# Moving the second scores of an attention unit behind the turned values and the next key projection

## The chip, the cores and the metric

The kernel runs on one core of a Trainium2 chip. The metric is the device time of one execution in microseconds (us); a profiled execution also gives a span, the time from its first to its last instruction. All times below are microseconds unless marked ns.

## The reference, cut to what matters

The input x is 64 sequences of 32 tokens with 512 features, 2048 tokens in all. Two blocks follow one another, each added to its input:

```
x = x + attn(cond(x))
x = x + ffn(cond2(x))
```

`cond` is an attention with 32 query heads and 8 key and value heads of width 128, rotary positions, a causal mask and a low-rank adapter chosen per sequence. `attn` is the second attention, the one that the change touches:

```
q, k, v = y @ w_q.T, y @ w_k.T, y @ w_v.T        # 32 heads of width 16
scores  = q @ k.T / sqrt(16)                     # within a sequence of 32 tokens
out     = softmax(scores) @ v
return out @ w_o.T
```

`cond2` and `ffn` are linear layers with routed low-rank experts (a router, the best two of eight, gates).

## The kernel before, in words

All matrices are held transposed, features over the 128 partitions and 512 tokens (a chunk, `c`) along the free axis. Every dense product in full precision is three matmuls of 128x512 (lines 433 to 435): each operand is split into a high part (ScalarE, line 724) and a low part (GpSimd, line 1375). A projection of 512 to 128 features is thus 12 such matmuls. Weights are streamed through three raw buffers into ten slots, in the order in which they are used; a slot is refilled as soon as its piece has been used for the last time, so ten pieces ahead.

The first attention takes 32 steps. The second attention takes 16 units, four per chunk (`u = 4c + hb`), each of eight heads. Because heads are 16 wide and scores are products of 32 rows, two heads share a 32-row group, and the scores of a unit come in two halves (`q` = 0 and 1: even and odd heads), called first and second scores here. A unit has these parts:

- TensorE (`unit`, line 634): the first scores (`scores2`, line 559; its matmuls are line 569) into the PSUM tile `att`; the values of the unit before (`values2`, line 573; matmuls on line 580), that is softmax times v, into four banks `pv0` to `pv3`; the second scores into `att` again; in some units a transpose of gates (`turn_gates`); the turned values (`turn`, transposes on line 470) of this unit's v; the key, query and value projections of the next unit (`proj2`: `sk`, `sq`, `sv`); and then work of the later layers of the chunks before, which depends on `c` and `hb`: for `hb` 0 the output projections, for 1 and 3 a router with its adapter's lower half, for 2 the first linear layer, for 1 and `c` over 1 also the last linear layer. Units 1 to 3 (`c` = 0) have no such work.
- ScalarE (`unit`, line 917): copies the scores out of `att` into `sT` (`scores_out2`, four copies), copies half of the attention output out of the `pv` banks into `o_f` (`attention_out2`, two copies), takes the exponent (line 810), makes the high part `o_hi` of the output (`attention_hi2`), copies the turned values out (`turned_values`, tile `v_t`), and splits weights.
- VectorE (`unit`, line 1286): copies the other half of the output (line 1201), transposes each half of the scores and subtracts the largest (`softmax_first2`, lines 1206, 1117, 1118), sums, divides and transposes back (`softmax_second2`, lines 1133 to 1136, tile `pT`), and copies the next unit's keys (line 1193, `k_f`) and queries (line 1188, `q_f`) out of their banks.
- GpSimd makes low parts; SyncE issues all transfers.

Two waits order the scores and two order the banks. Scores can't start before the scores ahead of them have been copied out of `att`:

```
                if u or q:
                    pe.wait_ge(s2_evac, u * 8 + q * 4)
```

The PSUM ring has four banks, given out in the order written by hand in `ring_order` (line 39); a name takes the next bank, and `opened` (line 441) waits until the name that had that bank before has been read. The four banks of `values2` are always 0 to 3, and the next name (the gates' transpose, or the turned values) takes bank 0 again. For a bank of `values2` the wait is for both engines that read all four of them:

```
                if name[0][:2] == "pv":
                    pe.wait_ge(o2_act, name[1] * 2 + 2)
                    pe.wait_ge(o2_dve, name[1] * 2 + 2)
```

The next unit's keys and queries overwrite `k_f` and `q_f`, which the second scores read; VectorE copies them only after its wait for the second scores' copies in `softmax_first2`.

Unit 0 has, in place of the values of a unit before it, the last output products of the first attention and then, behind its second scores, the adapter's upper half (`lora_o`), which VectorE adds to its sums (`add_b`, line 1102). In unit 2 ScalarE reloads the activations of the next chunk (`act_hi`) after the value projection of unit 3; its copies of the first scores of unit 3 come behind that.

Of the kernel before, what the change touches and what calls it, by code (L numbers as in the profile page):

```python
# [30 lines left out]
UNITS = CHUNKS * KC  # L31
# [130 lines left out]
def arrived(kind, c):  # L162
    return ITEM[kind, c, KC - 1] + 1
# [56 lines left out]
def build(nc, xT, pos, idx, idx_tile, mask, bias, consts, stream, outT, yT):  # L220
    with ExitStack() as ctx:
# [87 lines left out]
        def quarter(b):  # L309
            return slice(T * b, T * b + T)  # L310

        def tile(t):
            return slice(t * P, (t + 1) * P)
# [114 lines left out]
        def _(pe):  # L428
# [12 lines left out]
            def opened(name):  # L441

                assert next(order) == name, name
                if LAST[name] is not None:
                    taken(LAST[name])
                if name in PIECE_OF:
                    pe.wait_ge(lo_ok, ready(PIECE_OF[name]))
                return ring[USE[name][0]]

            def full(name, ins):  # L450
                ins.then_inc(ring_full[USE[name][0]], 1)
# [101 lines left out]
            def proj2(which, u):  # L553
                name, c = (which, u), u // KC
                out = opened(name)
                pe.wait_ge(lo_ok, arrived("y", c))
                full(name, block_of(out, name, (act_hi[0], act_lo[0])))

            def scores2(u, q):

                for which in ("sq", "sk"):
                    taken((which, u))
                if u or q:
                    pe.wait_ge(s2_evac, u * 8 + q * 4)
                else:
                    pe.wait_ge(o_ok, STEPS * 4)
                for t in range(TILES):
                    for r in range(GROUP):
                        ins = nc.tensor.matmul(att[:, r, tile(t)], k2_f[quarter(r), tile(t)],  # L569
                                               q2_f[quarter(r), q, tile(t)], start=True, stop=True)  # L570
                ins.then_inc(s2_full, 1)
# [62 lines left out]
            def unit(u):  # L634

                c, hb = divmod(u, KC)
                scores2(u, 0)
                if u == 0:
                    for which in ("ho", "y0", "y1", "y2", "y3"):
                        wo(which, STEPS - 1)  # L640
                else:
                    values2(u - 1)
                scores2(u, 1)
                if c > 1 and hb == 1:
                    turn_gates(1, c - 2)
                if c and hb == 2:
                    turn_gates(0, c - 1)
                if u == 0:
                    lora_o(CHUNKS - 1)
                taken(("sv", u))  # L650
                turn(("svT", u), lambda t: v_f[:, tile(t)])
                if u < UNITS - 1:
                    for which in ("sk", "sq", "sv"):
                        proj2(which, u + 1)
                if c and hb == 0:
                    for j in range(KC):
                        out2(j, c - 1)
                if c and hb in (1, 3):
                    logits(hb // 2, c - 1)
                    down(hb // 2, c - 1)  # L660
                    turn_logits(hb // 2, c - 1)
                if c and hb == 2:
                    for j in range(KC):
                        base(0, j, c - 1)
                        up(0, j, c - 1)
                if c > 1 and hb == 1:
                    for j in range(KC):
                        base(1, j, c - 2)
                        up(1, j, c - 2)
# [50 lines left out]
        def _(act):  # L720
# [78 lines left out]
            def scores_out2(u, q):  # L799
                act.wait_ge(s2_full, u * 2 + q + 1)  # L800
                if u or q:
                    act.wait_ge(sT2_free, u * 2 + q)
                for r in range(4):
                    src = att[quarter(r), :, :].rearrange("p g (a t) -> p a g t", a=TILES)
                    copy(sT2[quarter(r), :, :].rearrange("p (a g) t -> p a g t", a=TILES), src[:, :, :, quarter(r)])\
                        .then_inc(s2_evac, 1)
# [66 lines left out]
            def turned_values(u):  # L873
                out = full(("svT", u))
                if u == 0:
                    act.wait_ge(zeroed, 2)
                for q in range(2):
                    ins = copy(of_parity(v2_t[q], q), turned_of_parity(out, q))
                ins.then_inc(ring_free[USE["svT", u][0]], 1)
# [37 lines left out]
            def unit(u):  # L917
                c, hb = divmod(u, KC)
                scores_out2(u, 0)
                if u == 0:  # L920
                    for which in ("ho", "y0", "y1", "y2", "y3"):
                        refill(which, STEPS - 1)
                    hidden_o(CHUNKS - 1)
                else:
                    attention_out2(u - 1)
                exponent(soft2(u, 0), half(sc2, 0), HD2 ** -0.5)
                scores_out2(u, 1)
                if u:
                    attention_hi2(u - 1)
                if u == 0:  # L930
                    refill("b3", CHUNKS - 1)
                turned_values(u)
                if c > 1 and hb == 1:
                    hidden2(1, c - 2)
                if c and hb == 2:
                    hidden2(0, c - 1)
                exponent(soft2(u, 1), half(sc2, 1), HD2 ** -0.5)
                if u < UNITS - 1:
                    refill("sq", u + 1)
                    values_f("sv", u + 1)  # L940
                    refill("sv", u + 1)
                if c and hb == 0:
                    for j in range(KC):
                        residual_hi(j, c - 1)
                        refill(f"out{j}", c - 1)
                if c and hb in (1, 3):
                    logits_out(hb // 2, c - 1)
                    down_out(hb // 2, c - 1)
                if c and hb == 2:
                    for j in range(KC):  # L950
                        mid_out(j, c - 1)
                if c > 1 and hb == 1:
                    for j in range(KC):
                        refill(f"f{j}", c - 2)
                if c and hb in (1, 3):
                    route(hb // 2, c - 1)
# [55 lines left out]
        def _(dve):  # L1012
# [89 lines left out]
            def add_b(c):  # L1102
                for j in range(KC):
                    name = f"b{j}", c
                    free(name, tt(y_acc[:, j, :], full(name)[:, :], y_acc[:, j, :], ALU.add))
# [97 lines left out]
            def softmax_first2(u, q):  # L1203

                dve.wait_ge(s2_evac, u * 8 + q * 4 + 4)
                nc.vector.transpose(half(sc2, q), sT2[:, :, :]).then_inc(sT2_free, 1)
                dve.wait_ge(sT2_free, u * 2 + q + 1)
                less_largest(half(sc2, q))
# [77 lines left out]
            def unit(u, chain):  # L1286
                c, hb = divmod(u, KC)
                if u:
                    attention_out2(u - 1)
                softmax_first2(u, 0)  # L1290
                if u == 0:
                    for which in ("ho", "y0", "y1", "y2", "y3"):
                        add_y(which, STEPS - 1)
                        if which == "ho":
                            own_o(CHUNKS - 1)
                softmax_second2(u, 0)
                if c > 1 and hb == 1:
                    gated(1, c - 2)
                if c and hb == 2:
                    gated(0, c - 1)  # L1300
                softmax_first2(u, 1)
                if u == 0:
                    add_b(CHUNKS - 1)
                if u < UNITS - 1:
                    keys_out(u + 1)
                    queries_out(u + 1)
                softmax_second2(u, 1)
                if c and hb == 0:
                    for j in range(KC):
                        add_residual(j, c - 1)  # L1310
                if c and hb == 2:
                    for j in range(KC):
                        mid_lo(j, c - 1)
                if c and hb in (1, 3):
                    routed_logits(hb // 2, c - 1)
                if c > 1 and hb == 1:
                    for j in range(KC):
                        finish(j, c - 2)
                if c and hb in (1, 3):
                    routed(hb // 2, c - 1, chain)  # L1320
# [275 lines left out]
```

## Time and profile before

| what | value |
|---|---|
| median of 3 runs | 1856.25 us (1855.03 to 1857.85) |
| the profiled execution | 1856.18 us, its span 1854.4 us |
| busy: TensorE, VectorE, GpSimd, ScalarE | 94%, 68%, 55%, 44% of the span |
| mean granted TensorE clock | 0.98 of full speed |
| first and last second-attention scores | from 1345.3 us to 1753.8 us of the span |

The names of tiles leave out buffer numbers and suffix digits: `o_f` is `o2_f`, `sc` is `sc2`, and so on. PE is TensorE, PEld its weight loads, DVE VectorE, ACT ScalarE, POOL GpSimd. In the order of time a line gives the start, the duration, engine, line, operation, output<-inputs, shapes and the number of like instructions merged, and in brackets the idle time of the engine just before and what ended it. A merged line lasts from the first start to the last end. Matmuls are pipelined: the next one starts before the end given for the last.

### The profile page before, as it was taken

To read this page: it belongs to the slowest core of one execution; us is meant where nothing else is said; L and a number is where in the kernel's file an instruction comes from. 1 tells how busy PE (TensorE), PEld (TensorE's weight loads), DVE (VectorE), ACT (ScalarE), POOL (GpSimd) and SP (SyncE) were. 2 spreads that over 40 slices of the span, in tenths; PEclk is the share of its full clock that TensorE was granted. 3 is DMA by queue.
4 is the path that set the end of the run, shared out by engine and by line. 5 is a ranking of instruction groups with operands and counts; after the bars stand their busy time and mean duration, and the time that the engine had idled before them with its cause. 6 is when DMAs were issued, how large, how long until landed. Compare 5 with 4: busy or idle time off the path is not lost.

```text
span 1854.4 us, 27612 instructions
## 1 busy us (share of the span) xinstructions
PE 1745.0 (94%) x10656; PEld 1429.6 (77%) x10656; DVE 1258.9 (68%) x1854; ACT 808.3 (44%) x1400; POOL 1011.0 (55%) x726
## 2 busy tenths in 40 slices
PE   6789999999999999999999999999987988989887
PEld 4568888878888887888888788888775777777765
DVE  3797767677776767677676767777666667565632
ACT  4335444443444444344434434444455565454531
POOL 6546655665666566565656656565534544436340
PEclk9889999999999999999999999999998999999989
DMA  5223332333333233333323333332233222233311
GB/s 174 64 63 91 90 96 77 89 102 95 91 90 96 75 90 100 98 91 89 95 73 94 92 105 91 85 96 74 80 97 102 79 69 74 67 119 88 106 43 46
DMA packets 77746, 163.98 MB, mean 88 GB/s; under 512 B 8880, under 2 KB 9136, under 8 KB 76720
## 3 DMA queue, kind: packets, MB, share of 16 engines
q1 hardware_dynamic: 77616, 162.21, 29.4%
q8 instruction: 86, 1.41, 0.3%
q14 instruction: 44, 0.36, 0.1%
HBM read 153.78 MB, written 8.39 MB: 87 GB/s over the span
## 4 chain that ended last, share of the span: by engine, by line
PE 77%; DVE 11%; ACT 3%; POOL 3%; issue 3%; DMA 2%; POOLq 0%; DVEq 0%; SPq 0%; ACTq 0%
PE ring L433 23%; PE ring L434 22%; PE ring L435 22%; PE att L505 2%; POOL w_lo L1375 2%; PE att L433 2%; PE att L435 2%; PE att L434 2%; ACT sT L724 1%; PE ring L470 1%; DMA raw<-in_stream 1%; DVE sc L1135 1%; PE att L569 1%; DVE sc L1118 1%; PE ring L580 1%
## 5 line engine op out<-in xcount | busy, mean ns | idle before, releaser
L1375 POOL TENSOR_TENSOR w_lo<-raw,w_hi 128x512 fp32r<-128x512 f32 (+1 forms) x472 | 697.7, 1493 | 362.0 <-ACT w_hi L724 361.7
L433 PE MATMUL ring<-act_hi,w_hi 128*128 128x512 f32 x1200 | 478.8, 399 | 25.7 <-POOL w_lo L1375 17.1
L434 PE MATMUL ring<-act_hi,w_lo 128*128 128x512 f32 x1200 | 471.9, 393 | 0.0
L435 PE MATMUL ring<-act_lo,w_hi 128*128 128x512 f32 x1200 | 471.3, 393 | 0.0
L724 ACT ACTIVATE w_hi<-raw 128x512 fp32r<-128x512 f32 (+1 forms) x472 | 309.0, 677 | 93.2 <-DMA raw<-in_stream 49.4
L1375 POOL TENSOR_TENSOR q_lo<-roping,q_hi 128x512 fp32r<-128x512 f32 x128 | 166.2, 1298 | 242.9 <-ACT q_hi L724 242.9
L433 PEld LDWEIGHTS ring<-act_hi,w_hi 128*128 128x128 f32 x1200 | 228.3, 190 | 78.1 <-issue 17.3
L433 PE MATMUL ring<-o_hi,w_hi 128*128 128x512 f32 x704 | 278.0, 395 | 9.8 <-DVE o_lo L1089 8.1
L434 PE MATMUL ring<-o_hi,w_lo 128*128 128x512 f32 x704 | 275.7, 392 | 0.0
L435 PE MATMUL ring<-o_lo,w_hi 128*128 128x512 f32 x704 | 275.7, 392 | 0.0
L724 ACT ACTIVATE q_hi<-roping 128x512 fp32r<-128x512 f32 x128 | 81.0, 633 | 425.3 <-DVE roping L1084 425.3
L435 PEld LDWEIGHTS ring<-act_lo,w_hi 128*128 128x128 f32 x1200 | 227.6, 190 | 49.0
L434 PEld LDWEIGHTS ring<-act_hi,w_lo 128*128 128x128 f32 x1200 | 228.3, 190 | 47.4
L1079 DVE TENSOR_TENSOR roping<-ring,cos_t 128x512 f32<-128x512 f32 x160 | 110.0, 688 | 164.2 <-PE ring L435 156.6
L724 ACT ACTIVATE sT<-att 32x512 f32<-32x512 f32 x256 | 150.8, 589 | 106.9 <-PE att L435 101.1
L1084 DVE TENSOR_TENSOR roping<-roping 128x512 f32<-128x512 f32 x160 | 173.2, 1082 | 17.4 <-DVE roping L1081 0.9
L433 PEld LDWEIGHTS ring<-o_hi,w_hi 128*128 128x128 f32 x704 | 132.8, 189 | 38.5 <-issue 8.5
L435 PEld LDWEIGHTS ring<-o_lo,w_hi 128*128 128x128 f32 x704 | 132.7, 188 | 28.0
L434 PEld LDWEIGHTS ring<-o_hi,w_lo 128*128 128x128 f32 x704 | 132.8, 189 | 27.7
L1080 DVE TENSOR_TENSOR roping<-ring,sin_t 64x512 f32<-64x512 f32 x160 | 110.9, 693 | 5.0
L1081 DVE TENSOR_TENSOR roping<-ring,sin_t 64x512 f32<-64x512 f32 x160 | 109.5, 685 | 5.0
L810 ACT ACTIVATE sc<-sc 128x512 f32<-128x512 f32 x64 | 40.5, 633 | 152.6 <-DVE sc L1118 152.6
(113 smaller groups left out, 2266.2 us busy)
## 6 DMA issues: line engine op xcount, KB each, us to landing
raw<-in_stream SPq DMA_DIRECT2D x232, 320.0 KB, 2.9
raw<-in_stream SPq DMA_DIRECT2D x240, 256.0 KB, 2.6
raw<-in_xT SPq DMA_DIRECT2D x16, 256.0 KB, 2.9
y_T<-y_acc SPq DMA_DIRECT2D x4, 1024.0 KB, 4.8
raw<-y_T SPq DMA_DIRECT2D x16, 256.0 KB, 3.2
x<-in_xT SPq DMA_DIRECT2D x16, 256.0 KB, 3.7
out_T<-x SPq DMA_DIRECT2D x3, 1024.0 KB, 5.0
out_T<-x SPq DMA_DIRECT2D x4, 256.0 KB, 2.2
```

Of the source, the lines that this page charges most:

```text
L433: nc.tensor.matmul(out, w[0], x[0], start=start, stop=False)
L434: nc.tensor.matmul(out, w[1], x[0], start=False, stop=False)
L435: return nc.tensor.matmul(out, w[0], x[1], start=False, stop=stop)
L470: ins = nc.tensor.transpose(out[:, tile(t)], src(t), ident)
L505: ins = nc.tensor.matmul(att[:, b, tile(t)], v[quarter(b), t, :], p[quarter(b), heads, :], start=i == 0, stop=i == 2)
L724: return nc.scalar.activation(out, in_, ACT.Copy, scale=scale)
L810: nc.scalar.activation(s, s, ACT.Exp, scale=scale).then_inc(exp_ok, 1)
L1079: tt(r_cos[:, half, :], out[:, :], cos_t[:, c, :], ALU.mult).then_inc(rope_part, 1)
L1080: tt(r_sin[0:64, half, :], out[64:128, :], sin_t[0:64, c, :], ALU.mult).then_inc(rope_part, 1)
L1081: free(name, tt(r_sin[64:128, half, :], out[0:64, :], sin_t[64:128, c, :], ALU.mult))
L1084: tt(r_cos[:, half, :], r_cos[:, half, :], r_sin[:, half, :], ALU.add).then_inc(rope_sum, 1)
L1375: return nc.gpsimd.tensor_tensor(out, whole, f(hi), ALU.subtract)
```

## The change

In TensorE's order the second scores go from behind the values to behind the turned values and the key projection of the next unit. In ScalarE's order their copies go behind the high part of the output before and the copies of the turned values. In VectorE's order the first half of their softmax goes behind `add_b`, which only unit 0 has. The ring's order stays as it is.

```
--- before.py
+++ after.py
@@ TensorE, unit @@
                 else:
                     values2(u - 1)
-                scores2(u, 1)
                 if c > 1 and hb == 1:
                     turn_gates(1, c - 2)
                 if c and hb == 2:
...
                 taken(("sv", u))
                 turn(("svT", u), lambda t: v_f[:, tile(t)])
                 if u < UNITS - 1:
-                    for which in ("sk", "sq", "sv"):
-                        proj2(which, u + 1)
+                    proj2("sk", u + 1)
+                scores2(u, 1)
+                if u < UNITS - 1:
+                    proj2("sq", u + 1)
+                    proj2("sv", u + 1)
@@ ScalarE, unit @@
                 exponent(soft2(u, 0), half(sc2, 0), HD2 ** -0.5)
-                scores_out2(u, 1)
                 if u:
                     attention_hi2(u - 1)
                 if u == 0:
                     refill("b3", CHUNKS - 1)
                 turned_values(u)
+                scores_out2(u, 1)
@@ VectorE, unit @@
-                softmax_first2(u, 1)
                 if u == 0:
                     add_b(CHUNKS - 1)
+                softmax_first2(u, 1)
                 if u < UNITS - 1:
                     keys_out(u + 1)
                     queries_out(u + 1)
```

## Rows read from the trace of the kernel before

**Rows 1.** The page, part 1: busy time, share of the span, instructions of each engine.
```profile
PE 1745.0 (94%) x10656; PEld 1429.6 (77%) x10656; DVE 1258.9 (68%) x1854; ACT 808.3 (44%) x1400; POOL 1011.0 (55%) x726
```

**Rows 2.** Who waited for whom: total us, times, longest us.
```profile
PE att L569 <- ACT sT L724: 31.6, 12, 6.3
```

**Rows 3.** Busy time by stretch, TensorE, units 5 to 15: length, busy (count), clock, DMA.
```profile
1441.00:1755.00 314.00, 285.19 (x2457) 0.97 0.29 87
```

**Rows 4.** Order of time, unit 5.
```profile
1461.91 1.97 PE L580 MATMUL ring<-pT,v_t 32*128 32x128 f32 x64
1462.91 2.41 ACT L724 ACTIVATE sT<-att 32x512 f32<-32x512 f32 x4
...
1464.21 1.42 DVE L1201 COPY o_f<-ring 32x512 f32<-32x512 f32 x2 [2.50 <-PE ring L580]
...
1465.34 1.20 ACT L724 ACTIVATE o_f<-ring 32x512 f32<-32x512 f32 x2
...
1465.46 1.17 PE L569 MATMUL att<-q_f,k_f 32*128 32x128 f32 x32 [1.59 <-ACT sT L724]
...
1466.64 0.63 PE L470 MATMUL ring<-cst,v_f 128*128 128x128 f32 x4
```

**Rows 5.** Order of time, unit 13.
```profile
1685.25 1.20 ACT L724 ACTIVATE o_f<-ring 32x512 f32<-32x512 f32 x2
...
1686.55 0.63 PE L470 MATMUL ring<-cst,gate_x 128*128 128x128 f32 x4
```

**Rows 6.** Order of time, TensorE, unit 0: into and out of scores.
```profile
1345.36 1.17 PE L569 MATMUL att<-q_f,k_f 32*128 32x128 f32 x32 [0.36 <-DVE o_lo L1089]
1346.46 0.50 PE L433 MATMUL ring<-o_hi,w_hi 128*128 128x512 f32 x1
1346.80 0.39 PE L434 MATMUL ring<-o_hi,w_lo 128*128 128x512 f32 x1
1347.03 0.40 PE L435 MATMUL ring<-o_lo,w_hi 128*128 128x512 f32 x1
...
1359.97 0.39 PE L435 MATMUL ring<-o_lo,w_hi 128*128 128x512 f32 x1
1360.29 1.17 PE L569 MATMUL att<-q_f,k_f 32*128 32x128 f32 x32
```

**Rows 7.** Order of time, unit 1 and the start of unit 2.
```profile
1378.77 2.07 PE L580 MATMUL ring<-pT,v_t 32*128 32x128 f32 x64 [1.01 <-DVE pT L1136]
...
1382.64 0.63 PE L470 MATMUL ring<-cst,v_f 128*128 128x128 f32 x4 [0.91 <-DVE o_f L1201]
...
1387.86 0.71 DVE L1206 STREAM_TRANSPOSE sc<-sT 128x512 f32<-128x512 f32 x1
...
1389.32 1.08 DVE L1118 TENSOR_TENSOR sc<-sc,s_max 128x512 f32<-128x512 f32 x1
...
1392.50 1.17 PE L569 MATMUL att<-q_f,k_f 32*128 32x128 f32 x32 [1.02 <-DVE q_f L1188]
...
1393.74 2.43 ACT L724 ACTIVATE sT<-att 32x512 f32<-32x512 f32 x4 [0.63 <-PE att L569]
...
1395.71 3.16 PE L580 MATMUL ring<-pT,v_t 32*128 32x128 f32 x64 [2.04 <-DVE pT L1136]
```

**Rows 8.** Order of time, unit 0: its turned values.
```profile
1367.68 0.63 PE L470 MATMUL ring<-cst,v_f 128*128 128x128 f32 x4 [0.90 <-DVE y_acc L1105]
```

**Rows 9.** Order of time, units 3 and 4.
```profile
1423.49 1.20 ACT L724 ACTIVATE o_f<-ring 32x512 f32<-32x512 f32 x2
...
1437.31 2.07 PE L580 MATMUL ring<-pT,v_t 32*128 32x128 f32 x64 [1.01 <-DVE pT L1136]
```

**Rows 10.** Unit 6's wait in order of time; clock by stretch behind units 5's and 6's.
```profile
1487.57 1.17 PE L569 MATMUL att<-q_f,k_f 32*128 32x128 f32 x32 [3.24 <-ACT sT L724]
...
1465.50:1469.50 4.00, 3.99 (x47) 3.40 (x48) 3.15 (x6) 2.62 (x5) 1.10 (x1) 1.00 0.32 91
1487.60:1491.60 4.00, 3.99 (x43) 3.64 (x44) 3.17 (x6) 1.80 (x4) 0.00 (x0) 0.63 0.00 0
```

More of the change, by code:

```diff
@@ L642, in unit @@
                     values2(u - 1)
-                scores2(u, 1)
                 if c > 1 and hb == 1:
@@ L652, in unit @@
                 if u < UNITS - 1:
-                    for which in ("sk", "sq", "sv"):
-                        proj2(which, u + 1)
+                    proj2("sk", u + 1)
+                scores2(u, 1)
+                if u < UNITS - 1:
+                    proj2("sq", u + 1)
+                    proj2("sv", u + 1)
                 if c and hb == 0:
@@ L926, in unit @@
                 exponent(soft2(u, 0), half(sc2, 0), HD2 ** -0.5)
-                scores_out2(u, 1)
                 if u:
@@ L932, in unit @@
                 turned_values(u)
+                scores_out2(u, 1)
                 if c > 1 and hb == 1:
@@ L1300, in unit @@
                     gated(0, c - 1)
-                softmax_first2(u, 1)
                 if u == 0:
                     add_b(CHUNKS - 1)
+                softmax_first2(u, 1)
                 if u < UNITS - 1:
```

## The prediction

> **What bounds the kernel now.** I read the page first: TensorE is busy 94% of the span [rows 1], so time is won only where it stands still, and work that is moved from a standstill onto its busy path is paid in full. Next the waits: before line 569, the scores of the second attention, TensorE waited 31.6 us in 12 times for ScalarE to have emptied the earlier scores from the same PSUM tile [rows 2]. That is what the change aims at. The busy time by stretch then shows that in the later units, 1441 to 1755 us, TensorE idles 314.0 - 285.2 = 28.8 us in all [rows 3]. All but one of the 12 waits lie there (the longest, 6.3 us, is earlier, in unit 3), so 31.6 - 6.3 = 25.3 of the 28.8 us are this wait, and only 3.5 us are anything else.
>
> The order of time in one such unit (unit 5) decides the case [rows 4]. The values of the unit before end at 1463.88. ScalarE empties the first scores (2.41 us, to 1465.32), and at 1465.46 the second scores start. ScalarE goes on at once to its half of the attention output, o_f, which ends at 1466.54, and at 1466.64 the turned values start (line 470): 0.10 us behind o_f. That is no accident of unit 5. In unit 13 the first transposes (those of the gates, which go ahead of the turned values there) start at 1686.55, and o_f ended at 1685.25 + 1.20 = 1686.45 [rows 5]: 0.10 us again. They are written into the bank that the values have just filled, so they can't start before o_f has been copied out. The second scores lie wholly inside that gap. They wait, but they cost nothing.
>
> **The change, part by part.** *The second scores leave the gap.* What moves up, the turned values and the key projection, is held by o_f, and o_f stands where it stood: ScalarE's order up to and including it isn't touched. So in the later units the turned values start at the same distance from the unit's beginning as before, the gap stays (1.59 us of wait and 1.17 us of scores become 2.76 us of wait), and the scores are added behind the key projection, on the path.
>
> *The price of scores between projections.* In a dense stretch a block of scores costs 1.10 us from its start to the next matmul (1345.36 to 1346.46). Leading in, it starts 0.32 us behind a last full matmul (1359.97 to 1360.29), where the step is 0.23; leading out, the second matmul follows the first by 0.34, not 0.23 [rows 6]. 1.10 + 0.09 + 0.11 = 1.30 us per unit.
>
> The two switches between 32-row and full matmuls are 0.20 us of that. The Trainium skill, TensorEngine Tiling (Array Packing), section Tiling Modes, says that a change of the tiling mode drains TensorE, and the change adds two such switches to each unit, which speaks against it. Were a drain the rest of a full matmul, 0.39 - 0.23 = 0.16 us as an estimate, two would be 0.32 us and the whole some 2 us more over 15 units; the rows, at 0.20, are nearer to a part of a drain, and I keep them.
>
> *Units 4 to 15.* Unit 4's scores were hidden behind VectorE's o_f instead, with the same result. Seven units (4, 5, 6, 7, 9, 11, 13) cost 1.30 each. In 8, 10, 12 and 14 the old scores ran partly at half clock and held the turned values back a little beyond o_f; I take 1.0, between 1.30 and the 0.65 that would be left if all of it ran at half clock. Unit 15 has no key projection, and its end waits on ScalarE and VectorE, whose chain is later by 1.1. Sum 9.1 + 4.0 + 1.1 = 14.2 us. Nothing later absorbs it, by the 3.5 us above.
>
> *Units 0 to 3.* These have no other layer's work behind the projections, so the next unit's first scores wait for VectorE, which copies keys and queries behind the softmax of the second scores. In unit 1, turned values to next first scores were 1392.50 - 1382.64 = 9.86 us, with 1.02 us of wait for the queries at the end [rows 7]. Now the second scores start 3.45 us behind the turned values (their lead-in to the first matmul 0.40, twelve steps of 0.23, switch 0.32). ScalarE is free by then, though the old attention's high half and the turned values are now ahead of it. From scores to the start of their copies 1.24, copies 2.43, hand-over 0.03; VectorE from its transpose to the next first scores was 1392.50 - 1387.86 = 4.64, of which I take 0.39 off: the subtraction took 1.08 beside GpSimd's o_lo, 0.69 elsewhere, and o_lo moves ahead. So 3.45 + 1.24 + 2.43 + 0.03 + 4.25 = 11.40 us, 1.54 more than now. The values follow by the same 3.21 us (1395.71 - 1392.50), since they wait for the same softmax. Units 1 and 2 thus cost 1.55 each. Unit 0: its second scores were hidden too, behind the wait for the adapter's low half; now VectorE adds the adapter's output first, which frees the turned values from their 0.90 us wait [rows 8], 1367.68 - 0.90 = 1366.8. With the 7.95 us from scores to next first scores of the sum above, 1366.8 + 3.45 + 7.95 + 3.21 = 1381.4 against 1378.77: +2.6. Unit 3: the turned values hang on ScalarE behind the reload of y; its o_f ended at 1424.69. The reload starts when the value projection ends, 2.6 + 1.55 + 1.30, some 5.4 us later, so they start at 1424.69 + 0.10 + 5.4 = 1430.2. The softmax of the second scores had the whole wait to itself before; now it starts behind the key projection, at half clock some 1.2 us longer: 1430.2 + 3.45 + 1.2 + 7.95 + 3.21 = 1446.0 against 1437.31 [rows 9]. So the first four units cost 8.7 us. Lower bound: 4.3 (4 x 1.30 less unit 0's 0.90, VectorE keeping up); 8.7 comes from this case's own rows, so I take it.
>
> *The clock.* Where the gap was 3.24 us (unit 6), the granted clock of the next 4 us was 0.63, a mix of 1.2 and 2.4 GHz; behind unit 5's 1.59 us it stayed 1.00 [rows 10]. The new gaps of units 5, 7, 9, 11 and 13 are of some 2.1 to 3.0 us, between the two. No row shows such a gap; from both sides, none or all of them lose 4.0 x 0.37 = 1.5 us, 0 to 7.5. I take half, 3.8. The even units, at 3.24 + 1.17 = 4.4 us then, lose what they lost, or a second stretch (at most 5 x 1.5).
>
> *Other queues.* No DMA, GpSimd or SyncE instruction moves. Weight splits on ScalarE come some 2 us later in a unit, but for pieces ten blocks ahead: nothing. The earlier o_hi and turned-value copies are read by nobody who was late.
>
> Sum: 8.7 + 14.2 + 3.8 = 26.7 on the profiled execution's 1856.2 us, whose median of runs is 1856.25: 1882.9. The largest terms stand near their upper bounds, so I say 1881.
>
> **The rivals.** *Faster: the wait goes.* If the turned values and the key projection could run while ScalarE empties the first scores, 3.45 us of them would cover each of the 12 waits: 31.6 less the 2.9 by which the longest is over that, 28.7 us won, 8.7 + 1.3 lost: 1837.5. It decides where the turned values can start before o_f is out. For it speaks the size of the wait; against it the 0.10 us behind o_f, twice. 0.03.
>
> *No change.* A later wait in the unit takes up the 1.30 us. Then only the first units stay, at the least 4.3, at the most 8.7, and for a real zero these must vanish too, by VectorE keeping up. Against it: 3.5 us of other idle time in 314. 1856 to 1860. 0.04.
>
> *A cheaper loss.* The clock falls no oftener, and VectorE's chain in the first units costs its lower bound, and the switches hide: 4.3 + 12 x 1.10 = 17.5, so 1874; with two of today's half-clock stretches lost by chance, 1870. 0.18.
>
> *A dearer loss.* All five new gaps and two or three second stretches run into the half clock: 8.7, 14.2 with 2 for full drains, 7.5 and 4 make 36, so 1892. 0.15.
>
> **The numbers.** My forecast of 1876 to 1888 with its middle at 1881 has 0.60. The range, 1867 to 1892, takes in the cheaper loss and nearly all of the dearer. Faster by over 0.2% (3.7 us, about what a measurement of this kernel can tell from no change) 0.03, within 0.04, slower 0.93.
>
> **What would show it.** Right: in units 5 to 14 the turned values (or the gates' turn) start 0.1 us behind ScalarE's o_f, with the whole gap named as their wait for o_f; line 569 loses its wait for ScalarE; the scores stand between the key and query projections with no idle time, 1.3 us; in unit 1 the next first scores start 11.4 us behind the turned values, not 9.86, still waiting for the queries. Wrong: turned values that start before o_f ends; new idle time of TensorE that is smaller than before in 1441 to 1755; or a first-four cost near 4 us.

## The result, and the profile after

The changed kernel takes 1896.34 us (median of 4 runs, 1894.95 to 1899.67), the kernel before 1855.64 in the same measurement (4 runs): 2.2% slower, ratio 1.0221, 95% interval 1.0203 to 1.0239. The profiled execution took 1894.95 us with a span of 1893.2, 38.8 us more than the span before (40.7 by the medians). I had said 1881, and 1892 at the most: the direction was right, the size was not.

TensorE did not get more to do in instructions, but 17 us more of busy time against [rows 1], in a span that is longer still. The page of the changed kernel, part 1:

```profile
PE 1762.0 (93%) x10656; PEld 1436.8 (76%) x10656; DVE 1262.4 (67%) x1854; ACT 806.8 (43%) x1400; POOL 1011.9 (53%) x726
```

The wait at which the change aimed is gone: line 569 no longer waits for ScalarE [rows 2]. It was not saved, it moved: the turned values wait for o_f, of ScalarE and of VectorE, and the scores have 4.4 us left, for the queries in the first units. Who waited for whom in the changed kernel (total us, times, longest us; ScalarE's copies are now on line 726, VectorE's o_f on line 1203):

```profile
PE ring L470 <- ACT o_f L726: 38.9, 9, 7.1
...
PE ring L470 <- DVE o_f L1203: 11.1, 6, 1.9
...
PE att L569 <- DVE q_f L1190: 4.4, 4, 1.1
```

Unit 5 in order of time, which answers to [rows 4]:

```profile
1479.41 1.20 ACT L726 ACTIVATE o_f<-ring 32x512 f32<-32x512 f32 x2
...
1480.70 0.63 PE L470 MATMUL ring<-cst,v_f 128*128 128x128 f32 x4 [2.77 <-ACT o_f L726]
...
1483.71 0.39 PE L435 MATMUL ring<-act_lo,w_hi 128*128 128x512 f32 x1
...
1484.03 1.17 PE L569 MATMUL att<-q_f,k_f 32*128 32x128 f32 x32
...
1485.14 0.50 PE L433 MATMUL ring<-act_hi,w_hi 128*128 128x512 f32 x1
...
1485.47 0.40 PE L434 MATMUL ring<-act_hi,w_lo 128*128 128x512 f32 x1
```

o_f ends at 1479.41 + 1.20 = 1480.61, the turned values start 0.09 us later, and the whole gap, 2.77 us, is now their wait. The second scores stand between the key and the query projection without idle time: 0.32 + 1.11 + 0.33 less two ordinary steps of 0.23 is 1.30 us, to the hundredth what was forecast.

Unit 1, which answers to [rows 7] (a line that counts fewer than the 64 matmuls of a block of values, here 21, comes from a view that ended inside the block):

```profile
1386.47 0.63 PE L470 MATMUL ring<-cst,v_f 128*128 128x128 f32 x4 [1.82 <-DVE o_f L1203]
...
1389.80 1.17 PE L569 MATMUL att<-q_f,k_f 32*128 32x128 f32 x32
...
1397.76 1.17 PE L569 MATMUL att<-q_f,k_f 32*128 32x128 f32 x32 [1.12 <-DVE q_f L1190]
...
1400.97 1.43 PE L580 MATMUL ring<-pT,v_t 32*128 32x128 f32 x21 [2.04 <-DVE pT L1138]
```

From the turned values to the next first scores are 11.29 us (9.86 before; 11.40 forecast), still waiting for the queries, and the values follow by the same 3.21.

**Where the 38.8 us lie.** I compared the start of each block of values in both traces (those of a unit run in the next one, and a unit is counted up to where its own values start), and split each unit's growth in two. The one part is what the half clock costs: TensorE's busy time in all stretches whose granted clock is 0.50, halved, since at 1.2 GHz in place of 2.4 the same work takes about twice as long. It grew from 19.3 to 33.0 us behind 1335 us. Halving is a little too much: units 9 and 13 with one such stretch behind their gap (1.7 us by halving) took 38.05 or 38.06 us in the six kernels below that widen these gaps, and without one 36.43 to 36.46, so a stretch costs 1.6. The other part is the rest, called the path.

The code ahead of the second attention is the same in both kernels, but it did not take the same time. The first scores started at 1345.36 before [rows 6] and here after:

```profile
1343.96 1.17 PE L569 MATMUL att<-q_f,k_f 32*128 32x128 f32 x32 [0.36 <-DVE o_lo L1091]
```

These 1.4 us, with 1.8 us less of half clock (9.6 to 7.8), are no effect of the change: in the profiles of the twelve other kernels, whose code up to there is the same as well, the first scores start at 1343.1 to 1344.6 us. They stand in a line of their own:

```
                           forecast      measured: all = path + half clock
ahead of the first scores     -         -1.4 =  0.4 -  1.8
units 0 to 3                 8.7        11.8 =  8.8 +  3.0
units 4 to 15               14.2        29.9 = 17.5 + 12.3
behind the last values        -         -1.5 =  0.1 -  1.6
the clock                    3.8        (in the last three lines: 13.7)
sum                         26.7        38.8 = 26.9 + 11.9
```

So 9.9 of the 12.1 us that I missed are the clock behind the first scores. The path behind them is 3.6 us longer than forecast: 3.8 more in units 6 and 10, whose path grew by 3.1 and 3.0 where I had 1.30 and 1.0, and 0.3 less in all the rest. The shorter start took 1.4 off. In that rest misses cancel, which is luck: units 8, 12 and 14 grew by 1.4 to 1.8 where I had 1.0, units 9 and 13 by 1.6 and 1.7 where I had 1.30, unit 15 by nothing where I had 1.1, and unit 11, 10 of whose 25 us were at half clock, by nothing where I had 1.30. In units 6 and 10 the cause is on another engine. There ScalarE comes late to the reload of y. The first two lines below are unit 6 before, the others after, ScalarE in order of time:

```profile
1497.77 0.63 ACT L810 ACTIVATE sc<-sc 128x512 f32<-128x512 f32 x1 [2.00 <-DVE sc L1118]
...
1499.59 0.60 ACT L724 ACTIVATE v_f<-ring 128x512 f32<-128x512 f32 x1
```
```profile
1510.51 2.44 ACT L726 ACTIVATE sT<-att 32x512 f32<-32x512 f32 x4 [2.43 <-PE att L569]
...
1515.55 0.63 ACT L812 ACTIVATE sc<-sc 128x512 f32<-128x512 f32 x1 [1.95 <-DVE sc L1120]
...
1517.36 0.60 ACT L726 ACTIVATE v_f<-ring 128x512 f32<-128x512 f32 x1
1517.85 0.62 ACT L726 ACTIVATE act_hi<-raw 128x512 fp32r<-128x512 f32 x1
```

The exponent of the second half stands ahead of the weight splits, the copy of v (v_f; the expectations call it the high part of v) and the copies of the reloaded y. Its input comes later now, so all of these do: v_f started 10.8 us behind the unit's first transposes, those of the gates, before (1499.59 - 1488.75) and 13.2 after (1517.36 - 1504.19). Behind them come the four subtractions on VectorE that make the low part of the first linear layer's output (act_lo; the expectations call it the adapter's low half) and free its banks, and the values of units 6 and 10 wait for these. First before, then after:

```profile
1515.01 2.07 PE L580 MATMUL ring<-pT,v_t 32*128 32x128 f32 x64 [0.64 <-issue]
...
1632.51 2.07 PE L580 MATMUL ring<-pT,v_t 32*128 32x128 f32 x64 [1.73 <-DVE act_lo L1279]
```
```profile
1533.26 2.90 PE L580 MATMUL ring<-pT,v_t 32*128 32x128 f32 x64 [1.97 <-issue]
...
1663.39 3.29 PE L580 MATMUL ring<-pT,v_t 32*128 32x128 f32 x64 [3.03 <-DVE act_lo L1281]
```

The clock behind three gaps of the changed kernel, units 5, 9 and 11 (stretch; length; busy time and count of PE, PEld, DVE, ACT, POOL; granted clock; DMA share and GB/s):

```profile
1480.70:1484.70 4.00, 4.00 (x38) 3.21 (x41) 3.20 (x5) 1.81 (x4) 1.29 (x1) 1.00 0.22 70
1592.20:1596.20 4.00, 3.97 (x15) 3.52 (x16) 3.20 (x5) 1.81 (x4) 1.41 (x2) 0.57 0.29 86
1668.50:1674.20 5.70, 5.67 (x16) 4.55 (x16) 4.83 (x7) 1.81 (x4) 1.29 (x1) 0.50 0.04 17
```

Units 5 and 9 have gaps of the same length, 2.76 and 2.73 us; behind the one the clock stayed at 2.4 GHz, behind the other it was mostly 1.2. Unit 11, whose values had waited 3.03 us just before, lost the most, 4.2 us. That made me doubt that the gaps as such are what costs.

### The profile page after: what moved, and what is told of

The parts are those of the page before. It is cut to its first block, busy times and chain, and to the rows that moved or that the text cites. A ratio compares the mean times of both kernels' runs of the same rounds, so it can differ in the third digit from the quotient of the medians.

```text
span 1893.2 us, 27612 instructions
## 1 busy us (share of the span) xinstructions
PE 1762.0 (93%) x10656; PEld 1436.8 (76%) x10656; DVE 1262.4 (67%) x1854; ACT 806.8 (43%) x1400; POOL 1011.9 (53%) x726
## 4 chain that ended last, share of the span: by engine, by line
PE 77%; DVE 10%; ACT 5%; POOL 3%; issue 3%; DMA 2%; POOLq 0%; DVEq 0%; SPq 0%; ACTq 0%
PE ring L433 22%; PE ring L434 22%; PE ring L435 22%; ACT sT L726 3%; PE att L505 2%; PE ring L470 2%; POOL w_lo L1377 2%; PE att L433 2%; PE att L435 2%; PE att L434 2%; PE ring L580 1%; PE att L569 1%; DMA raw<-in_stream 1%; DVE sc L1120 1%; POOL act_lo L1377 1%
## 5 line engine op out<-in xcount | busy, mean ns | idle before, releaser
L433 PE MATMUL ring<-act_hi,w_hi 128*128 128x512 f32 x1200 | 485.4, 405 | 26.6 <-POOL w_lo L1377 15.8
L434 PE MATMUL ring<-act_hi,w_lo 128*128 128x512 f32 x1200 | 476.7, 397 | 0.0
```

The lines of the kernel that those rows point to most:

```text
L433: nc.tensor.matmul(out, w[0], x[0], start=start, stop=False)
L434: nc.tensor.matmul(out, w[1], x[0], start=False, stop=False)
```

## The experiments

In this table stands what each kernel's profiled execution lost to the half clock, worked out as above for each unit, that is from the values that run in it to those that run in the next. For units 5, 9 and 13 the unit's idle time stands ahead of it. Times are medians of the runs, from which a profiled execution can differ by some us (e1's took 1897.8 and e7's 1897.4, each the longest of its four). Each row is one execution, so a single entry of it may come out otherwise in the next. The expectations call values by the unit in which they run (unit 7 for those of unit 6).

```
             us    lost in unit              5           9          13           8    12   all from
                   1    4    7    11    (idle, lost)                                      1335 on
before    1855.6   0    0    0    0    1.59 0     1.49 0     1.49 0     1.5  1.7   19.3
after     1896.3  1.4  2.5  2.5  4.2   2.76 0     2.73 1.7   2.74 0     2.7  1.7   33.0
e1        1892.9  2.9  1.6  3.0  1.7   1.59 0     1.54 0     1.56 0     3.1  1.7   37.5
e2        1871.8  3.8  1.6  0    0     1.59 0     1.49 0     1.49 0     1.7  1.7   28.1
e3        1884.6   0    0   1.7  2.4   2.76 1.7   2.71 0     2.70 1.7   1.4  2.6   25.1
e4        1872.4   0    0    0   1.7   1.59 0     1.50 0     1.49 0     3.0  1.7   21.9
e5        1881.0   0   1.7   0    0    2.77 1.4   2.73 1.7   2.73 1.7   2.8  2.9   33.7
e6        1870.0  2.9  1.7   0   1.5   1.59 0     1.48 0     1.49 0     1.7  1.7   27.2
e7        1892.8  3.7  2.5  1.7  1.7   2.77 0     2.73 1.7   2.73 0     2.9  1.4   37.3
f1        1876.2   0    0    0    0    1.59 0     1.55 0     1.55 0     3.2  3.0   25.5
p1        1898.1   0   2.5  1.7  1.7   2.77 1.7   2.75 0     2.70 1.7   1.5  2.7   29.3
p2        1902.2  3.9  2.5  1.7  4.1   2.77 1.7   2.73 0     2.74 0     1.7  1.7   35.6
v1        1847.8   0    0   2.8  2.8   1.59 0     1.48 0     1.49 0      0    0    15.6
v2        1839.3   0    0    0    0    1.60 0     1.49 0     1.48 0      0    0     7.9
```

**e1_fill_gap.** On the changed kernel, second scores that nobody reads are put into the old place as well, so that the gap is filled again. It adds work and leaves nothing out.

```
                 else:
                     values2(u - 1)
+                    scores2(u, 1, kept=False)
```

> The changed kernel, but the second scores are computed twice: once, with the result thrown away (overwritten), in their old place behind the values, where TensorE only waits, and once in their new place. Theory (clock): the time that the prediction missed is TensorE's half-clock time, which the longer uninterrupted gap brings (the trace has 91 us of it behind 1330 us of the span, 50 before). With the gap broken up again, half-clock time goes back to some 50 to 60 us and the time falls from 1896 to 1878 to 1885, the path cost alone. Rival (path): the scores between the projections cost about twice the 1.30 us that I took; then the added work in the gap changes nothing, and the time stays at 1893 or above.

Measured: 1892.85 us (1891.64 to 1897.78), ratio to before 1.0200 (1.0184 to 1.0215). My theory, 1878 to 1885, fell. The gaps did shrink to 1.5 to 1.6 us, and units 5, 9 and 13 lost nothing; but the changed kernel had lost only 1.7 there, and units 1, 2, 3, 6, 7 and 10 now lost more than in it, in a profiled execution 4.9 us above the median. The rival's 1893 was met almost, though not by its reason: e4 below shows the path to be what I took it for.

**e2_first4 and e3_rest.** The change in units 0 to 3 alone, and in units 4 to 15 alone; all three engines' orders go by the same condition.

```
-                scores2(u, 1)
+                late = u < KC
+                if not late:
+                    scores2(u, 1)
...
                     proj2("sk", u + 1)
+                if late:
+                    scores2(u, 1)
```

> The change in units 0 to 3 alone. Theory: the prediction's sum for them, 8.7 us, was nearly right, plus 1 to 2 us of half clock: 1864 to 1867. Rival: the first units carry most of the loss, since VectorE's chain stands on their path: 1875 or more.

> The change in units 4 to 15 alone. Theory: 14.2 us of path, some 2.6 us because ScalarE comes late to the reload in units 6 and 10, and 10 to 13 us of half clock: 1882 to 1887. Rival (the first units carry most of it): 1872 or less.

Measured: 1871.81 us (1.0080, 1.0065 to 1.0095) and 1884.56 (1.0151, 1.0136 to 1.0167) on 1856.7. The losses nearly add up: 15.1 + 27.9 = 43.0, against 39.6 for the whole by the same before (40.7 by its own). e3 was as expected. e2 lies between its two theories: the first four units cost more than the 8.7 of my sum by the half clock, of which units 1 and 4, which lost nothing before, lost 3.8 and 1.6.

**e4_price.** On the kernel before, 32 discarded matmuls of the scores' shape behind the query projection; the second scores stay in their gap.

```
                     for which in ("sk", "sq", "sv"):
                         proj2(which, u + 1)
+                        if which == "sq":
+                            discarded(u)
```

> The kernel before, with 32 matmuls of the shape of the scores (on the identity matrix, result overwritten) added behind the query projection of units 1 to 15; nothing else moves, and the gap keeps its scores. Theory: a block of scores between projections costs 1.30 us, in units 0 to 2 mostly hidden by the wait for the queries: 11 or 12 x 1.30 + 3 x 0.3, so 1870 to 1873. Rival (path): a block costs 2 us or more through what it delays, 1878 or more.

Measured: 1872.43 us (1.0086, 1.0069 to 1.0103): as expected. TensorE in order of time, unit 5:

```profile
1472.52 0.39 PE L435 MATMUL ring<-act_lo,w_hi 128*128 128x512 f32 x1
1472.83 1.17 PE L577 MATMUL att<-cst 32*128 32x128 f32 x32
...
1473.94 0.50 PE L433 MATMUL ring<-act_hi,w_hi 128*128 128x512 f32 x1
1474.27 0.40 PE L434 MATMUL ring<-act_hi,w_lo 128*128 128x512 f32 x1
```

0.31 + 1.11 + 0.33 less 2 x 0.23 is 1.29 us, and units 4, 5, 9, 12 and 13 grew by 1.29 to 1.34 each. In units 1 to 3 the block mostly vanished in waits. The two switches between 32-row and full matmuls are again 0.18 of it. The Trainium skill, TensorEngine Tiling (Array Packing), section Tiling Modes, states that a change of the tiling mode drains TensorE. As full drains, two would be 0.32 us by my estimate, and the runs show 0.18 to 0.20.

**e5_without4 and e6_only4.** By now my theory was that the half clock hangs on units 1, 4, 7 and 11: each begins with values that wait anew because of the moved scores of the unit ahead (0, 3, 6, 10). So the change in all units but these four, and in these four alone (the edit is that of e2 with another condition).

> The change in every unit but 0, 3, 6 and 10. Theory (the excess over my sum, and most of the added half clock, come from new waits ahead of the values of units 1, 4, 7 and 11, which the moved scores of units 0, 3, 6 and 10 cause, and not from the gaps of the odd units): of the 39.6 us of the whole change the four units hold about 12 on the path (2.5 + 3.3 + 3.1 + 3.0) and some 8 to 10 of half clock, so about 1875 us (1871 to 1878), the granted clock of TensorE back at 1.00 ahead of the values of units 1, 4, 7 and 11. Rival (the half clock belongs to the gaps of all units alike, or is drawn anew in every arrangement): only the path is saved, 1884 us or more, with the half clock elsewhere.

> The counterpart: the change in units 0, 3, 6 and 10 alone. Theory: about 12 us of path and 8 to 10 of half clock on 1856, so 1876 to 1878 us, with the waits of 2 and 3 us ahead of the values of units 7 and 11 as in the whole change. Rival (half clock with the gaps of all units): 12 us of path and little more, 1868 us or less.

Measured: 1881.01 us (1.0129, 1.0114 to 1.0145) and 1870.01 (1.0069, 1.0053 to 1.0086). Neither theory met its numbers. Of mine, the place was right: in e5 units 1, 7 and 11 lost nothing; in e6 units 1, 4 and 11 lost 2.9, 1.7 and 1.5. But in e5 the gaps of units 5, 9 and 13, of which two had lost nothing in the whole change, lost 4.8 us, and units 8 and 12 lost 5.8, so the half clock took 33.7 us, no less than the 33.0 of the whole. And in e6 the path, counted from the first scores, was 10.8 us in the four units, not 12, and units 1, 4 and 11 gave 3.3 of it back: at half clock TensorE's idle time there fell (3.97 to 3.01, 0.98 to 0.20, 1.85 to 0.68), since what it would have waited for had come by then. So the gaps do cost, but not the same ones each time.

**e7_reload.** On the changed kernel, in units 6 and 10 ScalarE's exponent goes behind the copy of v and the first copy of y.

```
-                exponent(soft2(u, 1), half(sc2, 1), HD2 ** -0.5)
+                early = u in (6, 10)
+                if not early:
+                    exponent(soft2(u, 1), half(sc2, 1), HD2 ** -0.5)
                 if u < UNITS - 1:
                     refill("sq", u + 1)
                     values_f("sv", u + 1)
+                    if early:
+                        split_next()
+                        exponent(soft2(u, 1), half(sc2, 1), HD2 ** -0.5)
```

> The whole change, but in units 6 and 10 ScalarE takes the exponent of the second scores' half behind the high part of v and the first copy of the reloaded activations instead of ahead of both. Theory (ScalarE reaches the reload late, since that exponent now waits for a later softmax, and so the adapter's low half holds the values of units 7 and 11 up): the waits ahead of these values fall from 2.0 and 3.0 us to some 1.0 and 2.1 or less, the half clock there shrinks, 5 to 8 us below 1896. Rival (the reload is late for another reason, or the half clock does not hang on these waits): between 2.6 us below and no change.

Measured: 1892.81 us (1888.10 to 1897.42, a wide spread), ratio to before 1.0192 (1.0172 to 1.0212), 3.5 below after; the two intervals overlap, so this gain is not clear of the noise. The values of units 6 and 10 in order of time:

```profile
1536.23 2.07 PE L580 MATMUL ring<-pT,v_t 32*128 32x128 f32 x64 [0.46 <-issue]
...
1664.55 1.72 PE L580 MATMUL ring<-pT,v_t 32*128 32x128 f32 x50 [1.54 <-issue]
```

The waits fell from 1.97 and 3.03 to 0.46 and 1.54, the path of the two units from 3.1 and 3.0 to 1.5 each: that ScalarE's order delays the reload is shown. The half clock of units 7 and 11 fell from 6.7 to 3.4, but p1 below, with the long waits, also has 3.4 there, so that fall is not shown to be the edit's. In the profiled execution unit 1, in code that was not touched, lost 2.2 more, and that execution was longer than the changed kernel's; by the medians the gain, 3.5, lies between both theories.

**f1_filled.** To take all causes in the later units away at once: the change in units 4 to 15 alone, the gap filled as in e1, the exponent as in e7.

> The change in units 4 to 15 alone, with discarded second scores in the old place, so that the gap ahead of the turned values is no longer without work, and with ScalarE's exponent behind the reload in units 6 and 10. The discarded scores lie in the gap and add no path; the twelve moved scores remain. Theory (in the later units the added half clock hangs on the widened gap, 2.7 us where it was 1.5, and on the late reload): units 5, 9 and 13 lose no half clock, as in every arrangement whose gap was 1.5 to 1.6; only the path of about 16 us is left on 1857, so 1873 us (1870 to 1876), 9 to 14 below the 1884.6 of units 4 to 15 without the filling. Rival (half clock is drawn anew in any arrangement that is longer by the scores, filled or not): 1878 to 1884 us.

Measured: 1876.16 us (1.0114, 1.0094 to 1.0134), 8.4 below e3, with intervals that do not meet, and just outside the theory's range. Units 4, 5, 7, 9, 11 and 13 lost nothing at all, as the theory has it; the path of units 4 to 15 was 16.8. What was left over are units 6, 8, 10 and 12, whose gap was that of before (3.23 us in 8 and 12) and behind which the clock now stayed low about twice as long, 5.5 us more in all. Unit 5 and unit 8:

```profile
1467.00:1471.00 4.00, 4.00 (x40) 3.21 (x44) 3.20 (x5) 1.81 (x4) 1.29 (x1) 1.00 0.24 70
1548.70:1552.70 4.00, 4.00 (x16) 3.29 (x13) 3.20 (x5) 1.81 (x4) 1.28 (x1) 0.50 0.00 0
```

**p1_shift and p2_shift.** Does it depend on where in time a gap falls? On the changed kernel, one or two discarded blocks in unit 4, so that the same code behind them runs later.

```
                     proj2("sq", u + 1)
+                    if u == 4:
+                        for n in range(1):
+                            discarded(u)
                     proj2("sv", u + 1)
```

> The whole change, with 32 discarded matmuls of the scores' shape once, in unit 4, behind the query projection: everything behind is later by 1.3 us and otherwise as it was. Theory (of equally long gaps it depends on where a gap happens to fall in time whether the granted clock drops behind it): with the same idle time of 2.7 us in units 5, 9 and 13, at least one of them changes its outcome against the whole change (0, 1.7 and 0 us lost to the half clock), and the total moves by up to 4 us either way around 1897.6. Rival (the work between the gaps decides, which stays the same from unit 5 on): 0, 1.7 and 0 again, and 1897.6 us within 1.5.

> The same with two such blocks in unit 4, some 2.3 to 2.6 us later. Theory (where in time a gap falls): units 5, 9 and 13 differ again from the whole change or from the run with one block, the total within 4 us of 1898.8. Rival (the work between the gaps): 0, 1.7 and 0, and 1898.8 us within 1.5.

Measured: 1898.05 us (1.0223, 1.0204 to 1.0241) and 1902.24 (1.0251, 1.0226 to 1.0275). The outcomes of units 5, 9 and 13 were 1.7, 0, 1.7 and 1.7, 0, 0, where the whole change had 0, 1.7, 0, with the same idle time to 0.04 us. The times decide nothing: the first fits both theories, and the interval of the second, 1898.3 to 1907.4 us, takes in both. With one block, units 5 and 9:

```profile
1479.64:1483.64 4.00, 4.00 (x14) 3.20 (x15) 3.20 (x5) 1.81 (x4) 1.28 (x1) 0.66 0.18 58
1591.40:1595.40 4.00, 4.00 (x28) 3.23 (x32) 3.20 (x5) 1.82 (x4) 1.30 (x2) 1.00 0.33 87
```

Both stand the other way round than above. So the rival falls: the work between the gaps, which is the same from unit 5 on, does not settle which of equally long gaps is hit. That the shift settles it is not shown, since each kernel was profiled once and executions of one kernel differ too: the four runs of the changed kernel took 1894.95 to 1899.67 us, at mean granted clocks from 0.970 down to 0.966. The Trainium skill, TensorE: Matmul & The Clock Gate, Part 1, says that the gate goes by its own time, which does not start with the kernel; these runs agree with it. By that rule a second execution of the same kernel would be dealt new outcomes as well, and no run here tells the one from the other.

**v1_route.** If ScalarE's and VectorE's order ahead of o_f makes the gap, it can be shortened there. On the kernel before, the second scores stay where they are; in the units behind a router ScalarE copies the first scores ahead of the routing work of the unit before, VectorE copies its half of o_f and does the first softmax half ahead of the rest of the routing, and the turn of the first layer's gates goes behind the key projection. The edit moves two more things with these: ScalarE copies the turned values ahead of the exponent, and in the units with those gates VectorE copies keys and queries ahead of the second softmax half. In the cut below the lines for these are left out.

```
@@ TensorE (and the ring's order with it) @@
-                if c and hb == 2:
-                    turn_gates(0, c - 1)
...
                     proj2("sk", u + 1)
+                    if c and hb == 2:
+                        turn_gates(0, c - 1)
@@ ScalarE @@
                 scores_out2(u, 0)
+                if routed_before:
+                    route((u - 1) % KC // 2, (u - 1) // KC - 1)
@@ VectorE @@
                 softmax_first2(u, 0)
+                if u > KC and (u - 1) % KC in (1, 3):
+                    routed_rest((u - 1) % KC // 2, (u - 1) // KC - 1, chain)
```

> A different order on the kernel before, with the second scores left in their gap: in the units behind a router ScalarE copies the first scores ahead of the routing work of the unit before, VectorE adds its half of the output and the second softmax ahead of the rest of the routing, and in the units with gates to turn these go behind the turned values and the key projection. Theory (the gap of the later units is ScalarE's and VectorE's order of work ahead of o_f, and not a matter of the scores): two to five gaps shrink by some 2.4 us each and lose 1.5 of half clock less, 10 to 20 us below the kernel before. Rival (VectorE's chain binds as soon as ScalarE's does not): within 4 us of the kernel before.

Measured: 1847.79 us, ratio to before 0.9951 (0.9936 to 0.9965): faster, by 9.2 us, just short of the expected 10. Units 8, 12 and 14 became 3.0, 3.2 and 3.55 us shorter, and 8 and 12 lost nothing to the clock any more. Units 6 and 10 gained little or nothing (0.4 and -0.2 us), as their values now waited 3.17 and 4.86 us for the low half, the late reload again, and units 7 and 11 lost 2.8 us each to the half clock.

**v2_reload.** v1 with the edit of e7.

> The different order on the kernel before (1847.8 us), now with ScalarE's exponent of the second half behind the high part of v and the first copy of the reload in units 6 and 10. There the values of units 7 and 11 waited 3.2 and 4.9 us for the adapter's low half, behind which 2.75 us of half clock each were lost. Theory: these waits fall by some 2 us each and the half clock behind them to one stretch or none, 1839 to 1844 us. Rival (the transfers or VectorE hold the low half, not ScalarE's order): within 1.5 us of 1847.8.

Measured: 1839.34 us (1836.55 to 1840.12), ratio 0.9912 (0.9890 to 0.9934): 16.8 us below the kernel before. The values of units 6 and 10 in order of time, then unit 8's gap:

```profile
1510.46 2.07 PE L582 MATMUL ring<-pT,v_t 32*128 32x128 f32 x64 [0.31 <-DVE act_lo L1306]
...
1621.56 2.07 PE L582 MATMUL ring<-pT,v_t 32*128 32x128 f32 x64 [1.48 <-DVE act_lo L1306]
```
```profile
1533.02 1.17 PE L571 MATMUL att<-q_f,k_f 32*128 32x128 f32 x32 [0.85 <-ACT sT L727]
1533.13 1.20 ACT L727 ACTIVATE o_f<-ring 32x512 f32<-32x512 f32 x2
...
1534.43 0.63 PE L472 MATMUL ring<-cst,v_f 128*128 128x128 f32 x4 [0.24 <-ACT o_f L727]
```

o_f still decides when the turned values start, 0.10 us behind it, but the wait ahead of the second scores is 0.85 us where it was 3.23 in unit 8, and these lie in what is left of the gap. And over the whole of the later units, TensorE by stretch, against [rows 3]:

```profile
1440.00:1738.00 298.00, 278.95 (x2458) 230.20 (x2459) 197.26 (x353) 167.82 (x298) 147.81 (x106) 1.00 0.30 91
```

The granted clock is 1.00 throughout this profiled execution, and idle time is 19.1 us where it was 28.8. Units 4 to 15 are 16.3 us shorter than before, 9.0 by less half clock and 7.3 by a shorter path. The clock may in part be luck: over the whole kernel this execution was granted 0.989, the other three runs 0.982 to 0.985, though none of them took over 1.4 us longer.

## Why the prediction was wrong in size

*What bounds, and the mechanism: right.* The turned values hang on o_f, the scores had cost nothing in its shadow, and moved they are paid in full: 0.09 us behind o_f, no wait of line 569 for ScalarE, 1.30 us in unit 5 and 1.29 in e4. In units 7 and 11 it was VectorE's half of o_f, 0.15 us ahead of the turned values, that came last, where I had ScalarE's.

*Units 0 to 3: right in the path, not in all.* Forecast 8.7, path 8.8: 2.2, 1.4, 2.0 and 3.3 where I had 2.6, 1.55, 1.55 and 3.0. In unit 1 the next first scores started within 0.11 us of their sum.

*The clock: the step that failed.* I wrote that the new gaps lie between two rows, that none or all of five lose 1.5 us, and took half, 3.8. It was 13.7 behind the first scores. Two things were wrong with it, by the table. The five odd units lose more than half: the gaps of 2.70 to 2.77 us in units 5, 9 and 13 lost 0.93 us on average (18 gaps in six kernels, 10 of them hit; none of 24 gaps of 1.48 to 1.60 us was), while units 7 and 11 lost 1.9 and 2.8 on average in the five kernels in which their own scores and those of units 6 and 10 are moved (after, e3, e7, p1, p2). That is 7.5 in all, the upper end that I had named. In the changed kernel itself the half clock of units 7 and 11 came before the gap: the values behind their waits took 2.90 and 3.29 us, where they had taken 2.07. The other runs point the same way: e5, without the long waits, lost nothing at gaps of 2.09 and 2.82 us there, and v1, with waits of 3.17 and 4.86 us and gaps of at most 0.2, lost 2.8 in each; in p1, though, unit 7 lost its 1.7 behind the gap.

The second thing: I looked only at the gaps ahead of the turned values: with the scores of unit 0 moved, unit 1 lost half clock in 6 of 7 kernels, 2.7 us on average, with them in place in none of 7; with those of unit 3 moved, unit 4 did in 7 of 7, 2.1 us, otherwise in 1 of 7. These 4.8 us were in no term. Together 12.3; the profiled execution, at 13.7, had somewhat more, 1.7 of it in unit 0, which lost as much or more in 6 of the 7 kernels with its scores moved and in 2 of the other 7.

For the even units I had no change or a second stretch. Units 8 and 12 lost 2.18 us on average with their gap at 4.4 us. At 3.2 us they lost 1.67 where nothing was added to them (before, e2, e6) and 2.62 where a block was added and the gap kept (e1, e4, f1). So the wider gap as such shows no cost, but with the block behind it these units lost some 0.5 us more each than before.

*Other queues: wrong in one sentence.* I wrote that ScalarE's weight splits come some 2 us later, but for pieces ten blocks ahead, and cost nothing. In units 6 and 10 the copy of v and the reload of y stand behind the same exponent, and the reload is not ten blocks ahead: 3.8 us more than my sum, 3.1 of which e7 takes back.

*The rivals.* The dearer loss, at 1892, was nearest; it had 11.5 us for the clock, but no late reload and nothing in units 1 and 4. The faster rival would have needed turned values ahead of o_f; there are none (its sum also took only the longest wait to be over 3.45 us; those of units 10 and 14, 3.84 and 4.21 us, are too).

*What stays open:* what exactly, among a gap's length, its place in time and the shorter waits near it, decides that the clock falls. The runs show frequencies, from one profiled execution of each kernel, and that the same gap is hit in one and not in another.

## What to carry to other kernels

Work that stands inside a gap which something else ends costs nothing there; before moving it out, ask what ends the gap, and shorten that: the order on the engine that is late. Follow every engine whose input comes later through its whole queue, and find the first thing in it that is not far ahead. Where gaps of 2 to 3 us stand in a dense stretch, price the clock over all waits that grow, not over the one gap that is looked at, and as an average, since here the same gap was hit in one profiled execution and not in the next.

## What was not expected of the hardware

Equal gaps of 2.7 us on TensorE were followed by 2.4 GHz in 8 cases of 18 and by a stretch at 1.2 GHz in 10, in the changed kernel, p1 and p2 with the same work between them. And a lower clock is partly paid by waits: in e6 units 1, 4 and 11 lost 6.1 us to the half clock and grew by 2.8 only.
